# Scores issued five units ahead, 54 projection products inside the last two head pairs, and half of the context copies on ScalarE

### What is the reference?

```python
x = L0_attn_x                                   # (2, 512, 256) f32
x = x + 0.5 * moe(layernorm(x), gate_w, w1, w2, w3)
x = x + mla(layernorm(x), W_down, W_uk, W_uv, W_q, W_o)
x = x + 0.5 * moe(layernorm(x), gate_w, w1, w2, w3)

def mla(x, ...):                                # 16 heads of 128, latent 64
    latents = x @ W_down.T
    q, k, v = x @ W_q.T, latents @ W_uk.T, latents @ W_uv.T     # per head
    scores = q @ k.T / sqrt(128), causal
    return (softmax(scores) @ v).reshape(b, s, h * dh) @ W_o.T

def moe(x, ...):                                # 12 experts of 32, top 2, capacity 107
    probs = softmax(x @ gate_w.T); rw, sel = top_k(probs, 2); rw /= rw.sum()
    h = silu((xs @ w1.T) * (xs @ w3.T)) @ w2.T  # per expert, tokens within capacity
```

### What does the change do?

The scores of unit j+5, not j+4, are issued in step j, and their row maxima follow; the three banks stay. The pieces of the query products move one or more steps, and those of a pair's second half are finished a pair earlier. ScalarE, not VectorE, copies the context sums of the second batch element (two of four copies of a pair), behind its high part of unit j+2; the semaphore of these copies becomes two, one of each block. The last two pairs hold 54 products of the projection, where the last pair held 18; outputs 0 and 1 share a bank. TensorE and ScalarE no longer loop: their pairs are written out.

```diff
     QUERY_BANK = 7
-    QUERY_PIECES = {4: (2, 0, 0, 2), 5: (2, 0, 2, 4), 6: (2, 0, 4, 6),
-                    9: (2, 1, 0, 2), 10: (2, 1, 2, 4), 1: (1, 1, 4, 6)}
+    SCORES_LEAD = 5
+    QUERY_PIECES = {3: (2, 0, 0, 2), 4: (2, 0, 2, 4), 5: (2, 0, 4, 6),
+                    8: (2, 1, 0, 2), 9: (2, 1, 2, 4), 10: (2, 1, 4, 6)}
+    FIRST_PIECES = {1: (1, 1, 0, 3), 2: (1, 1, 3, 6), 4: (2, 0, 0, 3), 5: (2, 0, 3, 6),
+                    8: (2, 1, 0, 2), 9: (2, 1, 2, 4), 10: (2, 1, 4, 6)}
 
...
-    FIRST_QUERY_BANK = [4, 0]
-    OUT_BANK = [2, 0, 1, 7, 3, 2, 5, 4]
+    FIRST_QUERY_BANK = {(0, 0): 4, (0, 1): 0}
+    OUT_BANK = [7, 7, 2, 0, 1, 3, 5, 4]
 
...
-        def score_bank(r, j):
-
-            return bank[(r + j) % TURN]
+        def score_bank(i, j):
+
+            return bank[(i * UNITS + j) % TURN]
+
+        def out_of(n):
+
+            return bank[OUT_BANK[n]][:, n % 2 * D:(n % 2 + 1) * D]
+
+        def query_bank(i, t):
+
+            return bank[FIRST_QUERY_BANK.get((i, t), QUERY_BANK)]
 
         def beyond(i, j):
 
-            return isinstance(i, int) and i * UNITS + j >= NP * UNITS
+            return i * UNITS + j >= NP * UNITS
 
 
         @block.sync
...
-                if i + 1 < NP:
+                if 0 < i < NP - 1:
                     move_queries(i + 1, 0)
                 sp.wait_ge(far_hi, i + 1)
                 sp.wait_ge(far_lo, i + 1)
                 if i > 0:
                     sp.wait_ge(ctx_ps, 2 * B * (i - 1) + 1)
                 sp.dma_start_transpose(far_pT, far_parts).then_inc(far_turned, 16)
+                if i == 0:
+                    move_queries(1, 0)
             sp.wait_ge(clo_ready, B + 2 * B * (NP - 1))
             transpose_context(NP - 2, 0, NB, cT_mid)
             for b in range(B):
...
-                    pool.wait_ge(ctx_free, i * (2 * B) + (side * B + B + b + 1))
+                    pool.wait_ge(ctx_free[b], i * 2 + side + 1)
...
+                pool.wait_ge(u_lo, i * 2 + 1)
...
+            def take_context(i, side, b):
+
+                act.wait_ge(clo_ready, i * (2 * B) + (side * B + 1 + b))
+                act.wait_ge(ctx_ps, i * (2 * B) + (side * B + b + 1))
+                nc.scalar.copy(craw[:, b, :, :], bank[5 + b][:, 0:SB * (LAT + 1)].rearrange("p (q l) -> p q l", q=SB)).then_inc(ctx_free[b], 1)
+
...
+            def exponent(i, j):
 
                 u = j % UNITS
                 act.wait_ge(max_ready, i * UNITS + (j + 1))
@@ -640,7 +660,7 @@
                     act.wait_ge(far_lo, i + 1)
                 for n, (b, q, at) in enumerate(HEAD_UNITS[u % HU]):
                     cols = slice(at, at + P * (q + 1))
-                    last = nc.scalar.activation(far_prob[:, cols] if u == AFAR else prob[:, u % 2, cols], score_bank(r, j)[:, cols], ACT.Exp,
+                    last = nc.scalar.activation(far_prob[:, cols] if u == AFAR else prob[:, u % 2, cols], score_bank(i, j)[:, cols], ACT.Exp,
                                                 bias=nmax[:, u, n:n + 1], scale=-1.0)
                 last.then_inc(prob_ready, 1)
 
@@ -648,15 +668,19 @@
                 act.wait_ge(pT_ps, i * TURNED + turned(j))
                 nc.scalar.copy(pT_hi[:, j % 2, :], bank[3 + j % 2][:, :]).then_inc(pThi_ready, 1)
 
-            def attention_step(i, r, j):
+            def attention_step(i, j):
                 if not beyond(i, j + 3):
-                    exponent(i, r, j + 3)
-                if j == 7 and not beyond(i + 2, 0):
-                    split_queries(i + 2, 0)
-                if j == 2 and not beyond(i + 1, 0):
-                    take_queries(i + 1)
+                    exponent(i, j + 3)
                 if not beyond(i, j + 2) and (j + 2) % UNITS != AFAR:
                     split(i, j + 2)
+                if j in TAKEN_AT and TAKEN_AT[j][1] == 1:
+                    take_context(i, *TAKEN_AT[j])
+                if i == 0 and j == 2:
+                    take_queries(1)
+                if j == 5 and not beyond(i + 2, 0):
+                    split_queries(i + 2, 0)
+                if j == 10 and not beyond(i + 2, 0):
+                    take_queries(i + 2)
 
...
-            attention_step(0, 0, 0)
-            with act.Fori(0, NP // TURN) as turn:
-                for r in range(TURN):
-                    for j in range(1, UNITS + 1):
-                        attention_step(turn * TURN + r, r, j)
-            for i in range(NP // TURN * TURN, NP - 1):
+            attention_step(0, 0)
+            for i in range(NP - 1):
                 for j in range(1, UNITS + 1):
-                    attention_step(i, i, j)
+                    attention_step(i, j)
             for j in range(1, UNITS - 2):
-                attention_step(NP - 1, NP - 1, j)
+                attention_step(NP - 1, j)
 
...
-                dve.wait_ge(ctx_free, i * (2 * B) + (side * B + 2 * B))
+                for b in range(B):
+                    dve.wait_ge(ctx_free[b], i * 2 + side + 1)
...
             def attention_step(i, j):
-                if j in TAKEN_AT:
+                if j in TAKEN_AT and TAKEN_AT[j][1] == 0:
                     take_context(i, *TAKEN_AT[j])
                 if not beyond(i, j + 1) and (j + 1) % UNITS != AFAR:
                     split(i, j + 1)
-                if not beyond(i, j + 4):
-                    row_max(i, j + 4)
-                if j == 7 and not beyond(i + 2, 0):
+                if not beyond(i, j + SCORES_LEAD):
+                    row_max(i, j + SCORES_LEAD)
+                if j == 6 and not beyond(i + 2, 0):
                     split_queries(i + 2, 0)
                 if j in TAKEN_AT and TAKEN_AT[j][1] == B - 1:
                     invert_sums(i, TAKEN_AT[j][0])
...
+            row_max(0, 4)
...
             def add_attention(n):
-                dve.wait_ge(attn_ps, n + 1)
-                nc.vector.tensor_tensor(X[:, n, :], X[:, n, :], bank[OUT_BANK[n]][:, 0:D], ALU.add).then_inc(x_added[1], 1)
+                dve.wait_ge(attn_ps, max(n, 1) + 1)
+                nc.vector.tensor_tensor(X[:, n, :], X[:, n, :], out_of(n), ALU.add).then_inc(x_added[1], 1)
 
...
-                ahead, t, first, until = QUERY_PIECES[j]
+                ahead, t, first, until = (QUERY_PIECES if i else FIRST_PIECES)[j]
                 if beyond(i + ahead, 0):
                     return
                 if first == 0 and t == 0:
                     pe.wait_ge(u_taken, i + 1)
                 if first == 0 and t == 1:
-                    pe.wait_ge(u_lo, (i + 2) * 2 + 1)
+                    pe.wait_ge(u_lo, (i + ahead) * 2 + 1)
                 queries(i + ahead, t, first, until)
 
-            def scores(i, r, j):
+            def scores(i, j):
                 u = j % UNITS
                 first_use = {0: 0, 2: 1}
                 if u in first_use:
                     pe.wait_ge(u_moved[first_use[u]], i * 64 + 64 * (j // UNITS + 1))
-                if not (isinstance(i, int) and i == 0 and j < TURN):
+                if not (i == 0 and j < TURN):
                     pe.wait_ge(prob_ready, i * UNITS + (j - TURN + 1))
-                dst = score_bank(r, j)
+                dst = score_bank(i, j)
                 for n, (b, q, at) in enumerate(HEAD_UNITS[u % HU]):
                     cols = slice(at, at + P * (q + 1))
                     keys = slice(SEQ * b, SEQ * b + P * (q + 1))
...
                 unit = j % HU
                 if unit == 0 or unit == 2:
-                    pe.wait_ge(ctx_free, i * (2 * B) + (j // HU * B + unit // 2 + 1))
+                    if i * 2 + j // HU > 0:
+                        pe.wait_ge(ctx_free[unit // 2], i * 2 + j // HU)
...
-            def attention_step(i, r, j):
-                if not beyond(i, j + 4):
-                    scores(i, r, j + 4)
-                if j in QUERY_PIECES:
+            def attention_step(i, j):
+                if not beyond(i, j + SCORES_LEAD):
+                    scores(i, j + SCORES_LEAD)
+                if j in (QUERY_PIECES if i else FIRST_PIECES):
                     piece_of_queries(i, j)
                 for unit in CONTEXTS[j]:
                     context(i, unit)
...
-                scores(0, 0, j)
+                scores(0, j)
             pe.wait_ge(n_lo, 3)
             fold_W_q(3)
             queries(1, 0)
             pe.wait_ge(n_lo, 4)
             transposes(0, 0)
-            scores(0, 0, 2)
+            scores(0, 2)
             pe.wait_ge(m_lo, 3)
-            scores(0, 0, 3)
+            scores(0, 3)
+            scores(0, 4)
             pe.wait_ge(lat_ready, 1)
             pe.wait_ge(m_lo, 4)
-            pe.wait_ge(u_lo, 3)
-            queries(1, 1, 0, 4)
-            attention_step(0, 0, 0)
-            with pe.Fori(0, NP // TURN) as turn:
-                for r in range(TURN):
-                    for j in range(1, UNITS + 1):
-                        attention_step(turn * TURN + r, r, j)
-            for i in range(NP // TURN * TURN, NP - 1):
+            attention_step(0, 0)
```

(85 more changed lines are left out.)

### What did one profiled run look like?

One profiled execution on the slowest core, in us unless ns is written; L12 is line 12 of the kernel. 1 busy time (PEld: TensorE's weight loads), 2 busy tenths in 40 slices (PEclk: granted clock), 3 DMA queues, 4 the chain that ended last, 5 costly groups with the idle time before them and its releaser, 6 DMA issues.

```text
span 240.8 us, 6921 instructions
## 1 busy us (share of the span) xinstructions
PE 226.4 (94%) x2440; PEld 162.5 (67%) x2460; DVE 196.5 (82%) x591; ACT 155.1 (64%) x309; POOL 116.4 (48%) x179
## 2 busy tenths in 40 slices
PE   8799999999599999999999999999989999999995
PEld 2555469946377676776775867767767888865474
DVE  3988799987669989989899898998999637368793
ACT  2667873855378778787887788878878500344660
POOL 8342776692124676647746676468472400300320
PEclk9999999999889999999999999999999999999999
DMA  6999974011121418338264173432724140000005
GB/s 227 273 384 313 184 140 90 4 44 43 35 55 48 87 32 115 80 80 98 44 131 87 34 121 65 93 88 50 124 46 90 32 58 0 3 0 1 3 1 174
DMA packets 51587, 21.53 MB, mean 89 GB/s; under 512 B 42268, under 2 KB 51304, under 8 KB 51304
## 3 DMA queue, kind: packets, MB, share of 16 engines
q1 hardware_dynamic: 50360, 20.01, 38.1%
q10 hardware_dynamic: 1200, 1.18, 1.4%
HBM read 7.55 MB, written 1.05 MB: 36 GB/s over the span
## 4 chain that ended last, share of the span: by engine, by line
PE 38%; DVE 32%; issue 12%; ACT 10%; POOL 4%; DMA 1%; ACTq 1%; DVEq 0%; POOLq 0%
PE bank L1067 12%; DVE bank L901 11%; PE bank L1360 8%; DVE pT_lo L908 6%; ACT prob L643 4%; PE bank L1175 3%; ACT pT_hi L649 3%; DVE nmax L901 3%; PE bank L1258 2%; DVE craw L916 2%; PE bank L1266 2%; POOL wo_lo L466 2%; PE bank L1285 2%; DMA X<-in_L_attn_x_dram 1%; PE bank L1229 1%
## 5 line engine op out<-in xcount | busy, mean ns | idle before, releaser
L643 ACT ACTIVATE prob<-bank,nmax 128x384 f32<-128x384 f32 (+3 forms) x120 | 57.1, 517 | 24.5 <-DVE nmax L901 24.4
L901 DVE CUSTOM_DVE_ANT_0 bank<-bank,maskneg 128x384 f32<-128x384 f32 (+3 forms) x128 | 60.6, 506 | 1.9 <-PE bank L1258 1.9
L908 DVE TENSOR_TENSOR pT_lo<-bank,pT_hi 128x512 f16<-128x512 f32 x72 | 49.1, 681 | 9.9 <-ACT pT_hi L649 9.9
L649 ACT CAST pT_hi<-bank 128x512 f16<-128x512 f32 x72 | 42.9, 595 | 5.2 <-PE bank L1266 5.0
L1266 PE MATMUL bank<-ident,prob 128*128 128x128 f32 x288 | 45.9, 282 | 0.1
L1285 PEld LDWEIGHTS bank<-lat,pT_hi 128*128 128x128 f16 x288 | 26.8, 96 | 21.9 <-DVE pT_lo L908 16.5
L1285 PE MATMUL bank<-lat,pT_hi 128*128 128x65 bf16 x288 | 34.4, 194 | 3.8 <-DVE pT_lo L908 3.1
L478 POOL TENSOR_TENSOR cst<-craw,rsum 128x256 f32<-128x256 f32 x30 | 18.4, 612 | 38.2 <-DVE rsum L921 38.2
L1258 PE MATMUL bank<-latT_lo,wqo 128*128 128x384 bf16 (+3 forms) x128 | 34.4, 302 | 0.9
L1286 PE MATMUL bank<-lat,pT_hi 128*128 128x64 bf16 x288 | 34.3, 196 | 0.0
L1287 PE MATMUL bank<-lat,pT_lo 128*128 128x65 bf16 x288 | 34.0, 193 | 0.0
(11 more groups left out here) (192 smaller groups left out, 502.3 us busy)
## 6 DMA issues: line engine op xcount, KB each, us to landing
wqo<-stage SPq DMA_DIRECT2D x64, 64.0 KB, 2.0
wqo<-in_L_attn_W_o_dram SPq DMA_DIRECT2D x2, 1024.0 KB, 6.5
wqo<-in_L_attn_W_q_dram SPq DMA_DIRECT2D x1, 2048.0 KB, 13.1
out_dram<-X SPq DMA_DIRECT2D x8, 128.0 KB, 1.8
X<-in_L_attn_x_dram ACTq DMA_DIRECT2D x1, 512.0 KB, 6.4
cT<-in_L_attn_W_uk_dram SPq DMA_DIRECT2D x1, 512.0 KB, 15.1
cT<-in_L_attn_W_uv_dram SPq DMA_DIRECT2D x1, 512.0 KB, 10.2
cT<-in_L_ffn_w_dram SPq DMA_DIRECT2D x1, 384.0 KB, 4.6
```

Source lines behind the costliest of these rows:

```text
L643: last = nc.scalar.activation(far_prob[:, cols] if u == AFAR else prob[:, u % 2, cols], score_bank(r, j)[:, cols], ACT.Exp, bias=nmax[:, u ...
L649: nc.scalar.copy(pT_hi[:, j % 2, :], bank[3 + j % 2][:, :]).then_inc(pThi_ready, 1)
L901: last = nc.vector.tensor_tensor_reduce(out=src[:, at:at + P * (q + 1)], in0=src[:, at:at + P * (q + 1)], in1=maskneg[:, SEQ - P * (q + 1) ...
L908: nc.vector.tensor_tensor(pT_lo[:, j % 2, :], bank[3 + j % 2][:, :], pT_hi[:, j % 2, :], ALU.subtract).then_inc(pTlo_ready, 1)
```

### What were the times without the change?

| | before |
|---|---|
| median of three runs | 242.39 us (241.07 to 242.46) |
| profiled execution: its time, its span | 242.55 us, 240.8 us |
| TensorE busy | 226.4 us, 94% |
| VectorE busy | 196.5 us, 82% |
| ScalarE busy | 155.1 us, 64% |
| GpSimd busy | 116.4 us, 48% |
| granted TensorE clock, mean | 0.993 |
| chain that ended last, by engine | PE 38%, DVE 32%, issue 12%, ACT 10% |

### Did it help?

Slower: a run takes 2.7% more time than it did.

| | before | after |
|---|---|---|
| median | 242.43 us (4 runs, 241.07 to 244.18) | 248.95 us (4 runs, 248.63 to 249.29) |
| span of the profiled execution | 240.8 us | 246.7 us |
| TensorE busy | 226.4 us | 224.2 us |
| VectorE busy | 196.5 us | 195.2 us |
| ScalarE busy | 155.1 us | 159.5 us |

The ratio of after to before is 1.0272, with a 95% interval of 1.0226 to 1.0318: slower by 2.7%. The engines do nearly the same work as before; what grew is waiting.

A forecast was written before the change was run, and what follows sets the result against it. VectorE was taken to set the pace in attention, TensorE right behind it, and TensorE alone to be the chain after it. 242.4 - 3.3 (first six pairs) - 3.9 (products) + 0.6 (DMA, drain) = 235.8 us, range 231.5 to 239.5 us.

The forecast's parts named there:

- Taking two copies of 0.42 us a pair from VectorE, and going five ahead, saves 3.3 us in the first six pairs: Steady attention: VectorE needs some 13.4 us a pair; half a microsecond to 0.6 us saved in each of six pairs.
- The row that ScalarE waits for maxima: Inside attention: five units ahead should take away most of this wait of ScalarE; no size of its own.
- ScalarE has the room for the copies, at 79% busy: Inside attention: ScalarE, busy 11.07 of 14 us, can take VectorE's two copies, 0.85 us a pair.
- No change in the last two pairs from 36 more products: Last two pairs: they make no queries, so TensorE has room for 36 more products; about no change.
- 36 x 0.109 = 3.9 us less behind attention: Behind attention: TensorE alone is the chain, and 36 products of 0.109 us each go, 3.9 us less.
- The 0.3 us taken off for DMA: Behind attention: TensorE might now get to the last turned context before the DMA; 0.3 us off the gain.
- The drain starts behind ScalarE's copy: 0.3 us lost: Drain: it hangs on GpSimd's division, a 0.68 us link, which now starts behind ScalarE's copy; 0.3 us lost.
- The way to the other side: Attention: TensorE the limit, contexts and reciprocals wait; 0.4 us at 20 places, about 246.5 us; 0.06 for slower by over 1%.

### Why was the prediction wrong?

The prediction was 235.8 us, with 0.86 on faster; the kernel took 248.95 us, outside the range of 231.5 to 239.5 us and on the other side.

**The main cause.** The changed kernel is slower than the one before because TensorE's scores, now issued one unit earlier into the same three banks, wait for an exponential that stands behind other work in ScalarE's list. Scores of unit j+5 overwrite the bank of unit j+2, so they need that unit's exponential; in TensorE's list they stand in front of the context and transposes of the same step, and the transposes are what ScalarE's next high part needs. Transposes, high part, exponential, scores and the next transposes have become one ring of two steps, and all that ScalarE does between the high part and the exponential is added to it. In the trace TensorE waits 14.0 us for exponentials at that place, 20 times, and ScalarE 32.3 us for transposes (5.0 us before).

The lead costs most by itself: with four units ahead and all context copies on VectorE the kernel took 236.39 us, with five ahead and nothing else changed 244.43 us. From the changed kernel (248.95 us), with only the lead put back to four it took 243.07 us; with only ScalarE's context and query copies moved ahead of the high part, 240.33 us, 8.6 us less. The Trainium skill, page "PSUM — Partial Sum Buffer", section "Engine vs sequencer instructions", says that the queues of ScalarE and VectorE are strictly first in, first out and that matmuls keep their order. The trace agrees: the exponential of 0.71 us started only after a context copy of 0.38 us and a query copy of 0.61 us had been started ahead of it, and TensorE stood idle for 0.85 us.

Point by point, of the steps of the prediction:

- *Taking two copies of 0.42 us a pair from VectorE, and going five ahead, saves 3.3 us in the first six pairs.* This is the step that failed, in sign: 0.5 to 0.6 us were to be saved in each of the first six pairs, and a pair took 1.6 us more, 17.5 us where it had taken 15.9 us (the prediction had put it at 15.5 us, from a count of low parts). From its first context copy to the block of projection products attention took 117.1 us before (72.5 to 189.6) and 130.0 us after (69.2 to 199.2), 12.9 us more, though VectorE did less. The prediction added up busy time per engine and took it that TensorE and VectorE set the pace by their load. It looked at how much each engine does, not at what its next instruction waits for in the order of its list. The row that ScalarE waits for maxima was read as a loss to be cured. Curing it bought nothing: with the context copies on VectorE, going from four to five ahead took that wait from 10.1 us to 2.6 us, and the kernel took 8.0 us longer.
- *ScalarE has the room for the copies, at 79% busy.* It has the time but not at the place where they were put. With the lead put back to four, ScalarE's copies made the kernel 6.7 us slower than copies on VectorE (243.07 against 236.39 us). With the reciprocals moved behind the next low part, so that VectorE no longer stood in front of them, it took 238.9 us: 4.2 of the 6.7 us came from VectorE waiting for a copy of 0.38 us. At five ahead the same move changed nothing (248.97 us).
- *No change in the last two pairs from 36 more products.* This missed too. With both the lead and the copies undone (236.39 us) a steady pair took 0.3 us less than before, yet the stretch from the sixth pair's reciprocals to the block of products took 36.5 us instead of 34.4 us. If the products are the reason, about 2 of the 3.9 us that they save behind attention are paid inside it; no run changed them alone.
- *36 x 0.109 = 3.9 us less behind attention.* Right: 12.45 us instead of 16.37 us, 3.92 us. The 0.3 us taken off for DMA was not needed; TensorE worked through without a gap.
- *The drain starts behind ScalarE's copy: 0.3 us lost.* ScalarE's last context copy does stand in the chain, right in front of the last reciprocals at 195.22 us. From there to the block it takes 4.0 us in both kernels (185.66 to 189.63 us before, 195.22 to 199.19 us after). What the copy cost there was not measured alone.
- *The start of attention* was given no term. It gained 3.3 us (first context copy at 69.2 us instead of 72.5), of which about 1.4 us, by an estimate from executions with and without the slow stretch, is TensorE's clock (see the last section).
- *The way to the other side* named much of the mechanism: context sums behind scores that wait for a later exponential, and VectorE waiting for ScalarE's copy, at 0.4 us for each of 20 places: 246.5 us. Context sums did stand behind such scores, and TensorE waited for exponentials 20 times, 0.7 us each; that the counts agree is luck, as nothing said which 20 places. VectorE's wait for the copy cost nothing at five ahead. It called TensorE the limit of attention, and TensorE is busy for only 11.81 us of 14. The error lay in giving this way 0.06. It could have been worked out by following the ring: transposes 0.48 us, high part 0.58 us, exponential 0.75 us, scores 0.6 us, query products 0.43 us and context 0.37 us, 3.30 us in the trace with the hand-overs, make two steps, and two steps had taken 3.2 us before (15.9 us for ten). So the ring is longer than two steps had been even before ScalarE's copies of 0.4 to 0.6 us are put in it.

### What carries over to other kernels?

Before work is issued earlier into the same number of buffers, follow the ring: what frees the buffer, on which engine, and what else stands in that engine's list between the release and its cause. Room on an engine is room at a place of its list; put small extra work where the engine stands waiting (here in front of the high part, 8.6 us), and put a reader of another engine's small result one piece of work later than where it first could run (4.2 us at four ahead, nothing at five). When a change is a bundle, judge each part by itself: here the rest of the bundle gave about 6 us, and two parts of it took 12.6 us.

### What did the runs show of the hardware that was not expected?

TensorE's clock fell behind a wait at the start of attention, in most executions of the kernel before but not in all. In its trace TensorE stood idle there for 2.95 us, until 63.55 us, for a query split. These are windows behind it (stretch, its us, busy us of PE, PEld, DVE, ACT, POOL, each with its instructions, then PEclk, DMA share, GB/s):

```profile
62.00:68.00 6.00, 4.45 (x28) 3.00 (x29) 2.76 (x9) 2.69 (x6) 0.00 (x0) 0.73 0.26 58
...
64.00:65.00 1.00, 1.00 (x7) 0.45 (x5) 0.00 (x0) 0.00 (x0) 0.00 (x0) 0.88 0.49 114
65.00:68.00 3.00, 3.00 (x23) 2.32 (x22) 1.42 (x4) 1.18 (x2) 0.00 (x0) 0.50 0.31 69
68.00:69.00 1.00, 0.95 (x6) 0.62 (x6) 0.81 (x5) 0.18 (x1) 0.00 (x0) 0.92 1.01 190
```

TensorE first worked on at the full clock, the level of 2.4 GHz, for about 1.2 us; then the granted clock was 0.50, the level of 1.2 GHz, for some 3 us, with TensorE busy throughout. The first window above in the changed kernel, whose longest wait there is 1.31 us:

```profile
62.00:68.00 6.00, 5.66 (x73) 4.43 (x74) 5.43 (x20) 4.76 (x11) 0.00 (x0) 1.00 0.42 90
```

TensorE issued 28 matmuls there before and issues 73 now. The waits inside attention, up to 1.3 us each, left the clock of this trace at 1.00 throughout.

What the slow stretch costs is seen between executions of one kernel. Of 31 further executions of the kernel before, 8 had a mean granted clock of 0.999 or 1.0 and a span of 239.4 to 240.0 us, 20 had 0.992 or 0.993 and 240.7 to 241.5 us, and 3 had 0.986 and 242.1 or 242.2 us: 1.3 to 1.4 us for each step down. Of 45 executions of the changed kernel and its variants only 3 lay at 0.993, and these were 1.4 to 2.3 us longer than the others of their kernel. So the clock fell in some executions and not in others of the same program, and if the wait stood in all of them, it is not the whole condition; no run shows what else is one.

The Trainium skill, page "TensorE: Matmul & The Clock Gate", section "HAM oscillation — how this bites in real kernels", describes a kernel in which TensorE waits for DMA between groups of matmuls and each next group starts at the lower clock. The trace agrees in direction: here too the clock fell behind a wait, though about 1.2 us of work at the full clock came first.
